# Linear-attention stack between two macaron feed-forwards: the first and last ticks as written-out lists, and another order of the steady tick

## The diff under test

It replaces the ticks -34 to 57 by the ticks 2 to 31. In tick 2 (`OPENING`) every engine runs a list of its own that names each step of all eight tiles of the first feed-forward and of the first layer tiles, up to the state that tick 3 expects; in tick 31 (`CLOSING`) one that names the rest of the layers (jobs 56 to 63 in the main) and the last feed-forward. Between them a list of layer steps alone runs, in a new order. `a`, `b` and `rest` are gone. `Tile` has a flag `loose`, set in the two lists and in ticks 3 and 4, with which steps wait until the tile two before has left their buffer (`reused`); on ACT in `negative`, `log_den` and `gelu_h`; on DVE in `phi_q`, `phi_k` (four of them), `sum_kv`, `neg_ksum`, `over_ksum`, `sum_value`, `mean_v`, `attend`, `residual`, `stats`, `means` (two) and `z`; on POOL in `var_eps` and `rstd`. Waits of the same kind, for two tiles back, are put into the outer steps `var_eps`, `alpha`, `mean_square`, `beta` (DVE), `sd` and `sd_eps` (POOL). The first layer's weights are split in POOL's opening list instead of ahead of tick -29. The functions' own instructions are kept.

```diff
+OPENING, CLOSING = 2, 31
...
-    def __init__(self, job):
+    def __init__(self, job, loose=True):
...
     def l(k, lag):
         job = 2 * (tick - lag) + k
+        return Tile(job, tick < OPENING + 3) if job < JOBS else None
...
+def reused(eng, T, sem):
+    if T.loose:
+        at_least(eng, sem, T.n - 2)
...
+        reused(act, T, s.ff_down)
...
+    at_least(dve, F.f.sd_eps, F.n - 2)
...
+    at_least(dve, F.f.z, F.n - 2)
...
+        at_least(dve, F.f.beta, F.n - 2)
...
+        at_least(dve, F.f.x_new, F.n - 2)
...
+            at_least(pool, F.f.den, F.n - 2)
...
-    for tick in range(FIRST_TICK, END_TICK):
+    for tick in range(OPENING, CLOSING + 1):
```

The opening list of PE around the handover to layer 0, and then ACT's, its start and the calls between which the table changes:

```diff
+        outer_down(Outer(fin, 7), 0)
+        turn_c(Outer(fin, 2))
+        outer_down(Outer(fin, 7), 1)
+        turn_c(Outer(fin, 3))
+        project(Tile(0), KEY)
+        project(Tile(0), QUERY)
+        project(Tile(0), VALUE)
+        turn_c(Outer(fin, 4))
+        turn_c(Outer(fin, 5))
+        project(Tile(1), KEY)
...
+        turn_c(Outer(fin, 6))
+        project(Tile(2), KEY)
+        project(Tile(2), QUERY)
+        turn_c(Outer(fin, 7))
+        project(Tile(2), VALUE)
...
+        gelu(Outer(fin, 0), 0)
+        gelu(Outer(fin, 0), 1)
+        gelu(Outer(fin, 0), 2)
+        gelu(Outer(fin, 0), 3)
+        square(Outer(fin, 0))
+        normal(act, m, Outer(fin, 1))
+        z_hi(act, m, Outer(fin, 1))
...
+        exp(Tile(0))
...
+        exp(Tile(3))
+        gelu_o(Tile(0))
+        negative(Tile(4), KEY)
+        gelu_o(Tile(1))
+        negative(Tile(4), QUERY)
+        exp(Tile(4))
...
+        log_den(Tile(4))
+        gelu_h(Tile(0), 0)
...
+        gelu_h(Tile(0), 3)
+        exp(Tile(5))
+        gelu_h(Tile(1), 0)
...
+        gelu_h(Tile(1), 3)
+        recip(Tile(4))
...
+        recip(Tile(5))
+        gelu_ff(Tile(1))
```

POOL's opening list; ACT's closing list around the last layer tile; and DVE's closing list, first around the last layer tile, where `x_in` of outer tiles 0 and 1 stands ahead of the lines shown, then at its end:

```diff
+        sd_eps(Outer(fin, 0))
+        split_first_qkv()
+        sd(Outer(fin, 1))
...
+        sd_eps(Outer(fin, 5))
+        split_first_w1()
...
+        x_low(Outer(fin, 0))
+        x_low(Outer(fin, 1))
+        rms(Outer(fin, 7))
+        x_low(Outer(fin, 2))
+        rstd_c(Outer(fin, 4))
+        rstd_c(Outer(fin, 5))
+        x_low(Outer(fin, 3))
+        x_low(Outer(fin, 4))
+        x_low(Outer(fin, 5))
+        rstd_c(Outer(fin, 6))
+        rstd_c(Outer(fin, 7))
+        x_low(Outer(fin, 6))
+        x_low(Outer(fin, 7))
...
+        gelu_h(Tile(63), 3)
+        normal(act, m, Outer(fout, 0))
+        gelu_ff(Tile(63))
+        normal(act, m, Outer(fout, 1))
+        z_hi(act, m, Outer(fout, 0))
+        gelu(Outer(fout, 0), 0)
...
+        attend(Tile(63))
...
+        outer_stats(dve, m, Outer(fout, 0))
...
+        alpha(dve, m, Outer(fout, 0))
...
+        residual(Tile(63), 1)
...
+        mean_square(Outer(fout, 6))
+        beta(Outer(fout, 6))
+        add_squares(Outer(fout, 7))
+        outer_residual(Outer(fout, 6))
+        mean_square(Outer(fout, 7))
+        beta(Outer(fout, 7))
+        outer_residual(Outer(fout, 7))
```

The steady tick's new order, DVE's and then POOL's (that of PE and ACT changes as well):

```diff
+        z(l(0, 3), 1)
+        mean_v(l(1, 1))
+        sum_kv(l(0, 0))
+        attend(l(1, 1))
+        residual(l(1, 3), 1)
+        hi(l(1, 2), 0)
+        full(l(0, 3), 1)
+        residual(l(0, 1), 0)
+        stats(l(1, 3), 1)
+        hi(l(0, 3), 1)
+        means(l(1, 3), 1)
+        sum_value(l(0, 0))
+        over_ksum(l(0, 0))
+        stats(l(0, 1), 0)
+        means(l(0, 1), 0)
+        z(l(1, 3), 1)
+        mean_v(l(0, 0))
+        z(l(0, 1), 0)
+        round_kq(l(1, 0))
+        residual(l(1, 1), 0)
+        phi_k(l(1, 0))
+        residual(l(0, 2), 1)
+        neg_ksum(l(1, 0))
+        full(l(1, 3), 1)
+        hi(l(0, 1), 0)
+        phi_q(l(1, 0))
+        sum_kv(l(1, 0))
+        over_ksum(l(1, 0))
+        hi(l(1, 3), 1)
+        stats(l(0, 2), 1)
+        stats(l(1, 1), 0)
+        sum_value(l(1, 0))
+        attend(l(0, 0))
+        means(l(1, 1), 0)
+        round_kq(l(0, -1))
+        means(l(0, 2), 1)
+        phi_k(l(0, -1))
+        phi_q(l(0, -1))
+        z(l(1, 1), 0)
+        neg_ksum(l(0, -1))
...
+        var_eps(l(0, 1), 0)
+        rstd(l(0, 1), 0)
+        low(l(0, 3), 1)
+        split_next_qkv(l(0, 0))
+        split_next_w1(l(0, 0))
+        split_next_qkv(l(1, 0))
+        split_next_w1(l(1, 0))
+        low(l(0, 1), 0)
+        low(l(1, 3), 1)
+        var_eps(l(1, 1), 0)
+        rstd(l(1, 1), 0)
+        var_eps(l(0, 2), 1)
+        rstd(l(0, 2), 1)
+        low(l(1, 1), 0)
+        var_eps(l(1, 2), 1)
+        rstd(l(1, 2), 1)
```

More of the change, by code:

```diff
@@ L69, in __init__, with tiles_of @@
         self.chunks = t // 2 * FC
[L72 removed]
+def tiles_of(tick):
     def l(k, lag):
         job = 2 * (tick - lag) + k
[L77 to L88, removed]
+        return Tile(job, tick < OPENING + 3) if job < JOBS else None
+    return l
 def at_least(eng, sem, value):
@@ L584, in tensor_tick @@
[L584 to L623, removed]
@@ L783, in enter_hi @@
         act.activation(m.x_hi[:, F.t, :], m.ps_tz[:, :], ACT.Copy).then_inc(F.f.x_hi, 1)
-    gelu_h(l(0, 2), 2)
-    z_hi(act, m, rest(a(0, -29)))
-    gelu(a(1, -28), 2)
-    negative(l(1, 0), KEY)
-    gelu_o(l(0, 1))
-    gelu(a(1, -28), 3)
-    enter_hi(a(1, -20))
-    square(a(1, -28))
-    gelu_h(l(0, 2), 3)
-    gelu(a(0, -29), 0)
-    normal(act, m, b(0, 21))
-    full(l(1, 2), 0)
-    exp(l(1, 0))
-    gelu(a(0, -29), 1)
-    square(b(0, 22))
-    log_den(l(0, 0))
-    gelu_h(l(1, 2), 0)
@@ L802, in scalar_tick @@
-    gelu(b(1, 22), 0)
-    gelu_h(l(1, 2), 1)
-    z_hi(act, m, rest(a(1, -29)))
-    gelu_ff(l(0, 2))
-    gelu_o(l(1, 1))
-    gelu_h(l(1, 2), 2)
-    gelu(b(1, 22), 1)
-    gelu_h(l(1, 2), 3)
-    gelu(a(0, -29), 2)
-    z_hi(act, m, b(0, 21))
-    gelu(b(1, 22), 2)
-    gelu(a(0, -29), 3)
-    full(l(0, 1), 0)
-    gelu(b(1, 22), 3)
-    negative(l(0, -1), QUERY)
-    negative(l(0, -1), KEY)
-    exp(l(0, -1))
-    square(b(1, 22))
-    square(a(0, -29))
-    normal(act, m, b(1, 21))
-    normal(act, m, rest(a(0, -30)))
@@ L1150, in z_c @@
         normalise(dve, m.fz_c[:, F.par], token_source(m, F), m.fmv_c[:, F.par], m.frstd_c[:, F.par], F.f.z_c)
-    add_squares(a(1, -27))
-    stats(l(1, 2), 0)
-    means(l(0, 3), 1)
-    round_kq(l(0, 0))
-    over_ksum(l(1, 1))
-    mean_square(b(0, 21))
-    z_lo(dve, m, b(0, 20))
-    x_in(b(1, 18))
-    means(l(1, 2), 0)
-    phi_q(l(0, 0))
-    outer_stats(dve, m, rest(a(0, -30)))
-    beta(b(0, 21))
-    alpha(dve, m, rest(a(0, -29)))
-    beta(a(0, -27))
-    outer_residual(a(0, -27))
```

1134 lines of the change are left out of this document (969 added, 165 removed).

## What the kernel has to compute

```python
x = x + 0.5 * ffn(layernorm(x), w_up, w_down)
x = x + attn(layernorm(x), Wq, ..., ln2_b)          # 8 layers
x = x + 0.5 * ffn(layernorm(x), w_up, w_down)

def ternary_linear(x, w):                            # in ffn, twice, with an erf gelu between
    alpha = mean(abs(w)); w_t = sign(w) * (abs(w) > 0.5 * alpha)
    rms = sqrt(sum(x * x, -1)) / sqrt(d)
    return einsum('bsd,fd->bsf', x / (rms + 1e-8), w_t)

for i in range(8):                                   # in attn; fmap = elu + 1, gelu with tanh
    Q, K, value = fmap(x @ Wq[i] + bq[i]), fmap(x @ Wk[i] + bk[i]), x @ Wv[i] + bv[i]
    KV, Ksum = einsum('nsh,nsh->nh', K, value), sum(K, axis=1)
    V = Q * KV[:, None, :] / (Q * Ksum[:, None, :] + 1e-6)
    x = ln(gelu(V @ Wo[i] + bo[i]) + x, ln1_s[i], ln1_b[i])
    x = ln(gelu(gelu(x @ W1[i] + b1[i]) @ W2[i] + b2[i]) + x, ln2_s[i], ln2_b[i])
```

## Where the time went without the edit

| what | value |
|---|---|
| median of 3 runs | 927.53 us (926.24 to 928.54) |
| the profiled execution's own time | 928.71 us |
| its span in the profile | 926.9 us |
| mean granted TensorE clock of the span | 0.959 |

### Its profile

One profiled execution on the slowest core, in us unless ns is written; L12 is line 12 of the kernel. 1 busy time (PEld: TensorE's weight loads), 2 busy tenths in 40 slices (PEclk: granted clock), 3 DMA queues, 4 the chain that ended last, 5 costly groups with the idle time before them and its releaser, 6 DMA issues.

```text
span 926.9 us, 14284 instructions
## 1 busy us (share of the span) xinstructions
PE 855.2 (92%) x3915; PEld 601.6 (65%) x3915; DVE 823.6 (89%) x3349; ACT 795.8 (86%) x1138; POOL 443.4 (48%) x561
## 2 busy tenths in 40 slices
PE   3898469999999999999999999999999999985897
PEld 2788245666666666666666666666666666654786
DVE  6677567999999999999999999999999999966663
ACT  3784579999999999999999999999999999733871
POOL 3253512555555555555555555555555555333230
PEclk8799789999999999999999999999999999995998
DMA  5000000000000000000000000000000000000011
GB/s 153 1 8 3 27 0 10 1 15 1 21 1 16 13 10 0 15 13 10 3 14 21 1 15 0 21 1 16 12 0 1 1 1 1 1 0 1 24 35 35
DMA packets 19518, 12.04 MB, mean 13 GB/s; under 512 B 1160, under 2 KB 18288, under 8 KB 19440
## 3 DMA queue, kind: packets, MB, share of 16 engines
q1 hardware_dynamic: 19440, 11.13, 4.2%
HBM read 9.03 MB, written 2.10 MB: 12 GB/s over the span
## 4 chain that ended last, share of the span: by engine, by line
DVE 69%; PE 12%; ACT 9%; issue 8%; POOL 2%; DMA 0%; DVEq 0%; ACTq 0%; POOLq 0%
DVE z L859 16%; DVE st L845 10%; DVE x_fm L1069 5%; DVE phi_k L982 5%; DVE kvf L993 4%; DVE phi_q L972 4%; DVE mv L852 4%; DVE e L965 4%; DVE vf L1034 3%; DVE x_hi L1077 3%; PE bank L544 3%; PE bank L394 2%; DVE y L1042 2%; ACT hsq L771 2%; ACT fh L764 2%
## 5 line engine op out<-in xcount | busy, mean ns | idle before, releaser
L1303 POOL TENSOR_TENSOR x_lo<-x_fm,x_hi 128x512 fp32r<-128x512 f32 x120 | 155.5, 1306 | 259.3 <-DVE x_hi L1077 259.3
L495 PE MATMUL bank<-h,w 128*128 128x512 f32 x512 | 260.5, 593 | 0.0
L737 ACT ACTIVATE h<-bank,par 128x512 f32<-128x512 f32 x256 | 167.1, 693 | 11.6 <-PE bank L402 10.6
L859 DVE TENSOR_SCALAR z<-bank,mv,rstd 128x128 f32<-128x128 f32 x512 | 169.2, 401 | 8.4 <-POOL rstd L1295 8.2
L400 PE MATMUL bank<-x_hi,w_hi 128*128 128x512 f32 x256 | 151.6, 592 | 1.6 <-ACT h L737 1.6
L1295 POOL TENSOR_TENSOR rstd<-ve,minus_half 128x4 f32<-128x4 f32 x128 | 132.8, 1037 | 10.7
L400 PE MATMUL bank<-x_hi,wqkv_hi 128*128 128x512 f32 x192 | 107.5, 560 | 11.2 <-DVE phi_q L972 10.1
L845 DVE BATCH_NORM_STATS2 st<-bank 128x6 f32<-128x128 f32 x512 | 112.8, 281 | 1.0 <-PE bank L394 0.9
L394 PEld LDWEIGHTS bank<-ident,y 128*128 128x128 f32 x512 | 62.3, 141 | 59.9 <-ACT x_fm L753 23.4
L402 PE MATMUL bank<-x_hi,w_lo 128*128 128x512 f32 x256 | 101.2, 395 | 0.0
L401 PE MATMUL bank<-x_lo,w_hi 128*128 128x512 f32 x256 | 101.1, 395 | 0.0
(11 more groups left out here) (102 smaller groups left out, 1780.7 us busy)
## 6 DMA issues: line engine op xcount, KB each, us to landing
x_tm<-in_x SPq DMA_DIRECT2D x8, 256.0 KB, 4.0
raw_w<-in_W SPq DMA_DIRECT2D x8, 256.0 KB, 2.7
w<-in_W SPq DMA_DIRECT2D x8, 256.0 KB, 2.9
out<-x_tm SPq DMA_DIRECT2D x8, 256.0 KB, 2.3
raw_qkv<-in_Wk SPq DMA_DIRECT2D x8, 64.0 KB, 2.0
raw_qkv<-in_Wq SPq DMA_DIRECT2D x8, 64.0 KB, 2.4
...
```

What stands on the lines that cost most here:

```text
L495: mm = pe.matmul(m.ps_o[:, :], m.w2[T.weights][:, c, :], m.h[:, T.par, c, :], start=c == 0, stop=c == FC - 1)
L737: act.activation(m.h[:, T.par, c, :], m.ps_h[c % 2][:, :], ACT.Gelu_apprx_tanh, bias=column(m, B1, T.layer, c, FC)).then_inc(s.gelu_h[T.pa ...
L859: last = dve.tensor_scalar(dst[:, j, :], src(j), mv[:, j, 0:1], scale[:, j:j + 1], ALU.subtract, ALU.mult)
L1303: pool.tensor_tensor(m.x_lo[:, T.slot, :], m.x_fm[:, T.slot, :], m.x_hi[:, T.slot, :].bitcast(F32), ALU.subtract).then_inc(done, 1)
```

## Expected

No engine has much left overall: DVE fills the middle, and idle time at both ends can be won. Opening -26.4, closing -18.6 and middle +1.5 make -43.5, from 927.53 to 884.0 us; range 866 to 906.

## Timing with the edit

The kernel now needs 3.5% less time.

The changed kernel takes 894.29 us (median of 4 runs, 893.79 to 895.82), the kernel before 927.34 on the same occasion: a ratio of 0.9646, with a 95% interval from 0.9631 to 0.9661, so 33 us less. The profiled execution took 893.9 us for a span of 892.1, where the earlier trace rows stand for a span of 926.9: 34.8 us less. The forecast was 884.0 with a range from 866 to 906: the direction and the range held, the middle of it was 10 us too low.

The account below looks back on a forecast made before the run.

Parts of the forecast that it names:

- The first outer tile: Opening: gelus ahead of normal(1) on ACT start some 6.7 us sooner; -9 us, ends -3 and -13.
- the handover: Opening to layer 0: project(0) behind turn_c(3) instead of all eight turn_c; -10.4 us, ends -7 and -11.
- the hole: Closing, gelu_ff(63) to first outer gelu: norms and alpha moved among the last layer tiles; -19 us, ends -16 and -20.
- the order at the tail: Closing's end: mean_square and beta of 6 ahead of add_squares(7), residual(6) sooner; -1.6 us, ends 0 and -4.
- The drain: Closing, up to gelu_ff(63): takes DVE work from the hole, lengthening the way to residual(63); +4 us, ends 0 and +9.
- The last feed-forward: Closing's outer tiles: six of eight enters gone, clock no longer starts low, PE's work stays; -2 us, ends 0 and -5.
- The ramp: project(0) to tile 0's z of LN2: ACT is the floor, two table loads fewer; 56 us, so -7, ends 0 and -10.
- own pace: Rival: loops bind outer tiles and ramp, not list order; only handover and hole pay; 906 us, chance 0.14.
- The steady tick: Middle, 28 ticks: same operations, DVE has no gap to give; +1.5 us in all, ends -1 and +6.
- the two places that I named: Steady tick: hi(1,3) close behind hi(0,1), round_kq(1,0) as x_lo of tile (0,3) ends; each 0 to 0.1 us.
- the tick rubs a little: Rival: 0.4 us of blocking a tick, 11 us over 28 ticks; 895 us, chance 0.09.
- The waits: Reuse waits in opening, closing and first two steady ticks: mostly met when reached; 0 us, other end +2.

Follow-up runs that it names:

- o1: Changed kernel with normal(1) again ahead of the four gelus of outer tile 0 in ACT's opening list: 902.41 us.
- c1: Changed kernel with the norms of the last feed-forward's first outer tiles late (18 DVE calls behind full(63), normal(0) behind gelu_ff(63)); x_in stays: 910.54 us.
- c2: Changed kernel with add_squares(7) again ahead of mean_square(6) and beta(6) at DVE's end: 896.91 us.
- h1: Changed kernel with the old handover: all eight z_c, turn_c, enter_full and enter_hi ahead of layer tile 0's first steps: 910.87 us.
- r1: Changed kernel with 32 spare matmuls in PE's idle stretches of the ramp, into a bank nothing reads: 892.36 us.
- v1: Changed kernel with job 1's output projection in bank o instead of v, its project_o and gelu_o directly behind job 0's: 893.01 us.
- f1: Changed kernel with v1's edit, DVE's round_kq and mean_v ahead of both z, and ACT's gelu_o behind negative in the steady tick: 892.75 us.
- s4: Changed kernel with its reuse waits on every layer tile instead of the first and last ones alone: 901.79 us.

## Review

### Why the forecast was right, and where it was off

**Right by its own steps.** The first outer tile (-9 forecast, -11.8, and o1 puts 8.1 on the one edit), the handover (-10.4 forecast, -10.7 between the two traces; undone inside the new opening it costs 16.6, since the terms aren't independent), the hole (-19, -18.5; 17.3 by c1) and the order at the tail (-1.6, 1.6 by the trace of c2). All of these were idle time with a named wait in one row and another call of the list that could fill it.

**Right in size alone.** The drain came out at +4.7 for +4, but not by the step that was named, the norms moved into it: c1 took 18 of their calls out again and gave back 1.0. x_in, which the forecast moved as well, stayed in c1, and the rest has no cause shown. The tail's -4.5 lies outside the stated ends (0 and -4): the 2.8 us of the clock were no term of the sum. The last feed-forward's -4.2 for -2 lies inside its ends and was not tested.

**The ramp: the step "ACT is the floor" failed.** ACT's work was counted rightly: 53.68 us in the stage against 53.1 forecast, with eight table loads. But I let its idle time fall from 12.1 us (63.0 - 50.91) to 3, and it fell to 9.5 (63.2 - 53.68): 2.8 us more of work and 2.6 less of idle time cancel. The trace has this idle time in ten waits of ACT, 8.7 us of it for PE: for projections ahead of `negative`, for turn_c and for project_o in the rows below, and 0.4 for turn_z. The rest is one wait for DVE. The view of ACT's waits from 79.77 to 142.9 us (us in total, times, longest):

```profile
ACT e L926 <- PE bank L395: 4.2, 5, 1.7
ACT x_fm L1013 <- PE bank L387: 2.9, 2, 1.7
ACT bank L964 <- PE bank L464: 1.2, 1, 1.2
```

h1 took the four enters off ACT and the ramp grew no shorter; r1 gave PE the higher clock in a part of it for 0.5 us; v1 took one bank out of the way and 2.1 us went, which f1, at a lower clock, didn't repeat. So ACT's amount of work doesn't set the ramp. That the way of single tiles through banks and ACT's table order does is argued, not shown. It is what the rival "own pace" said of the ramp, whose price for the whole, 906, was too high because it took the outer tiles along.

**The steady tick: a size was off.** Forecast 0.05 us a tick (ends -0.04 and +0.2), measured 0.33, outside the ends. Of the two places that I named one does rub, 0.06 us, though not against x_lo. The 0.26 us come from what I left out: how far the new order sets z from the means whose root POOL must make. From the end of means(l(1, 3), 1) at 461.04 (460.67 + 0.37) DVE has 1.30 us of other work, and its z can start on the root after 1.47. The trace of before had POOL's part of that, and the diff the list of what lies between. The rival "the tick rubs a little" gave 895 and met the time, with another cause than its own.

**The waits** were put at 0. What they cost at the ends was not measured, so this is neither shown nor refuted. In the steady tick, where the change has them in its first two ticks alone, s4 shows no cost in most places, and one where an instruction needs what the one just before it has made.

**What cancelled, by luck.** The two misses are 15.6 us on one side (7.1 and 8.5); the outer tiles at both ends and the tail are 7.9 on the other (2.8, 2.2 and 2.9), and the rest is 0.9. With the misses and the rest alone the time would have come to 884.0 + 16.5 = 900.5, still in the range, but 16.5 us from its middle instead of 10.
